# Straight-line code in place of hardware loops on four engines of a two-layer transformer kernel

**Profile.** How to read it: one execution, slowest core, us unless ns; L and a number is a source line. 1 busy time by engine, 2 the same in 40 slices (tenths; PEclk the granted TensorE clock), 3 DMA queues, 4 the chain that set the end, 5 groups by cost and what they waited for, 6 DMA issues and landing times. The chain is left out here.

```text
span 2961.1 us, 85309 instructions
## 1 busy us (share of the span) xinstructions
PE 2793.9 (94%) x26880; PEld 2558.5 (86%) x26880; DVE 2250.9 (76%) x6196; ACT 1860.9 (63%) x6939; POOL 1578.7 (53%) x1816
## 2 busy tenths in 40 slices
PE   6999999899999999998899999999989999999858
PEld 5888888689999999997899999999988888887446
DVE  6988888877777777776877777777768888888725
ACT  5888989755555555555444444444458989898535
POOL 3666666466666666666322222222215666665666
PEclk9999999999999999999999999999999999999979
DMA  6000000010000000000100000000010000000254
GB/s 227 17 20 15 18 14 15 2 63 11 11 11 11 11 11 11 11 11 15 35 11 12 13 11 11 11 11 11 5 47 16 18 14 18 14 18 2 102 158 145
DMA packets 56375, 87.46 MB, mean 30 GB/s; under 512 B 6958, under 2 KB 42799, under 8 KB 55472
## 3 DMA queue, kind: packets, MB, share of 16 engines
q1 hardware_dynamic: 48848, 66.97, 7.2%
q0 software_dynamic: 6528, 16.92, 1.6%
q10 hardware_dynamic: 864, 1.84, 0.2%
HBM read 58.28 MB, written 28.48 MB: 29 GB/s over the span
## 5 line engine op out<-in xcount | busy, mean ns | idle before, releaser
L675 ACT ACTIVATE L_probs<-bank,L_neg_max 128x128 f32<-128x128 f32 x2048 | 716.7, 402 | 123.9 <-DVE L_neg_max L760 123.1
L675 ACT ACTIVATION_READ_ACCUMULATOR L_probs<-bank,L_neg_max 128x1 f32 x2048 | 497.0, 243 | 0.0
L766 DVE COPY L_probsT<-bank 128x512 f32<-128x512 f32 x512 | 341.5, 686 | 111.4 <-PE bank L545 109.5
L1903 ACT ACTIVATE M_inter<-bank 128x512 f32<-128x512 f32 x256 | 153.2, 599 | 388.7 <-PE bank L69 388.7
L67 PE MATMUL bank<-W_hi,M_nT_hi 128*128 128x384 f32 (+1 forms) x1024 | 370.3, 362 | 7.9 <-DVE M_qkv L1488 4.2
L760 DVE TENSOR_REDUCE L_neg_max<-bank 128x4 f32<-128x512 f32 x512 | 327.3, 680 | 29.9 <-PE bank L535 29.8
L69 PE MATMUL bank<-W_lo,M_nT_hi 128*128 128x384 f32 (+1 forms) x1024 | 347.2, 339 | 0.0
L68 PE MATMUL bank<-W_hi,M_nT_lo 128*128 128x384 f32 (+1 forms) x1024 | 346.1, 338 | 0.0
L1970 DVE TENSOR_TENSOR M_inter_lo<-M_inter,M_inter_hi 128x512 fp32r<-128x512 f32 x256 | 187.3, 732 | 174.4 <-ACT M_inter_hi L1904 167.1
L545 PE MATMUL bank<-constants,L_probs 128*128 128x128 f32 x2048 | 303.7, 280 | 12.8 <-ACT L_probs L675 10.7
L67 PE MATMUL bank<-W_hi,M_inter_hi 128*128 128x256 f32 x1024 | 294.4, 288 | 5.6 <-DVE M_inter_lo L1970 3.1
(11 more groups left out here) (342 smaller groups left out, 9018.5 us busy)
## 6 DMA issues: line engine op xcount, KB each, us to landing
L_ctx_in<-in_ctx SPq DMA_DIRECT2D x64, 256.0 KB, 2.6
M_tile<-M_sorted SPq DMA_DIRECT2D x72, 130.0 KB, 2.3
x_all<-in_x SPq DMA_DIRECT2D x8, 1024.0 KB, 10.5
raw_weights<-in_weights SPq DMA_DIRECT2D x2, 4096.0 KB, 15.6
hs<-M_hs SPq DMA_DIRECT2D x64, 128.0 KB, 1.7
M_hs<-hs SPq DMA_DIRECT2D x31, 256.0 KB, 2.6
raw_weights<-in_weights SPq DMA_DIRECT2D x1, 2048.0 KB, 8.0
M_sorted<-M_fill SPq DMA_DIRECT2D x12, 130.0 KB, 2.7
```

The costliest lines, as they stand in the source:

```text
L675: last = act.activation(probs[:, k % UNITS, i, :], score_bank[u][:, i, :], ACT.Exp, bias=neg_max[:, u, i:i + 1], scale=-1.0, accum_out=sum ...
L766: dve.tensor_copy(probsT[:, k % UNITS], pT_ps[k % UNITS]).then_inc(pT_ready, 1)
L1903: act.activation(inter[:, e % 2], up_bank[e % 2], ACT.Gelu).then_inc(M.inter_ready, 1)
```

**Timings so far.**

- median of 3 runs: 2965.93 us
- the profiled execution: its time, its span: 2963.21 us, 2961.1 us
- busy share of the span: TensorE matmul (PE), weight load (PEld): 94%, 86%
- VectorE (DVE), ScalarE (ACT), GpSimd (POOL): 76%, 63%, 53%
- instructions counted: 85309
- first attention, in the trace: about 45 to 560 us
- mixture of attentions: about 600 to 1400 us
- mixture of MLPs: about 1440 to 2210 us
- second attention: about 2225 to 2735 us
- packets of the instruction queues (q8 and q14): 75 with 1.23 MB, 60 with 0.49 MB

**Task.**

```python
x = x + L0_xattn(layernorm(x), ctx)        # 16 heads, three dilated branches, combined by their log-sum-exp
x = x + L0_ffn(layernorm(x))               # see below
x = x + L1_xattn(layernorm(x), ctx)        # 16 heads, causal
x = x + L1_ffn(layernorm(x))               # 8 experts, top-1 routing

def L0_ffn(x):
    n1 = layernorm(x, ln1_w, ln1_b)
    rw = gating(n1, smha_sim, smha_gates)            # weights of 8 experts for each token
    q, k, v = (einsum('btc,ech,bte->bth', n1, w, rw) for w in (q_proj, k_proj, v_proj))
    hs = x + einsum('bth,ehc,bte->btc', causal_attention(q, k, v), o_proj, rw)
    n2 = layernorm(hs, ln2_w, ln2_b)
    rw2 = gating(n2, moe_sim, moe_gates)
    return hs + einsum('btei,eic,bte->btc', gelu(einsum('btc,eci->btei', n2, w1)), w2, rw2)
```

**Patch.**

`pairs` and `parities` get an argument `unrolled`. Where it is true, every step is emitted as straight-line code with integer indices, and there is no loop. It is true for the calls of TensorE, ScalarE, VectorE and GpSimd in both attentions and both mixtures. The calls of SyncE, which starts the transfers, keep their loops. What a step computes, the buffers and the order of the instructions that compute stay as they are.

```diff
-        def pairs(eng, step):
+        def pairs(eng, step, unrolled=False):
+            if unrolled:
+                for p in range(NP):
+                    step(p, p % 2)
+                return
             for p in range(HEAD):
                 step(p, p % 2)
             if NP > HEAD + 4:
...
-                pairs(pe, step)
+                pairs(pe, step, True)
...
-                pairs(act, step)
+                pairs(act, step, True)
...
-                pairs(dve, step)
+                pairs(dve, step, True)
...
-                pairs(pool, step)
+                pairs(pool, step, True)
...
-def parities(eng, count, step, ahead=2, begin=0):
+def parities(eng, count, step, ahead=2, begin=0, unrolled=False):
+    if unrolled:
+        for n in range(begin, count):
+            step(n, n % 2)
+        return
     for n in range(begin, ahead):
         step(n, n % 2)
...
-                parities(pe, NS, step, 4)
+                parities(pe, NS, step, 4, unrolled=True)
...
-                parities(act, NS, step, 4)
+                parities(act, NS, step, 4, unrolled=True)
...
-                parities(dve, NS, step, 4)
+                parities(dve, NS, step, 4, unrolled=True)
...
-                parities(pool, NS, step, 4)
+                parities(pool, NS, step, 4, unrolled=True)
...
-                parities(pe, NP, step)
+                parities(pe, NP, step, unrolled=True)
...
-                parities(act, NP, step)
+                parities(act, NP, step, unrolled=True)
...
-                parities(dve, NP, step)
+                parities(dve, NP, step, unrolled=True)
...
-                parities(pool, NP, step)
+                parities(pool, NP, step, unrolled=True)
```

**Forecast.** TensorE was taken to bound all four stages the diff touches. Gains of 6.6, 7.3 and 5.2 us sum to 19.1 us, and 2965.9 - 19.1 = 2946.8 us, predicted as 2947 us, range 2940 to 2958 us.

**After the run.** Change in run time: -0.65%.

The changed kernel takes 2946.3 us, the median of 4 runs (2945.05 to 2948.37), against 2966.35 us before (2964.82 to 2968.99). The ratio is 0.9935, with a 95% interval of 0.9921 to 0.9950, so about 15 to 23 us are gone.

What follows compares the result with a forecast made beforehand.

Steps and rivals of the forecast that it cites:

- a step of the old tail: All stages: steps already straight-line in the old trace, compared in pace with loop steps; 19.1 us in sum.
- only what a loop costs TensorE itself: Four stages: TensorE bounds them, so only its branch and register work can be won, 19.1 us.
- The closer matmuls of the tail: First attention: matmuls behind the first wait go closer together, 0.62 us for 0.71; a pair takes 0.15 us less.
- the attentions were forecast to give 6.6 us: Both attentions: a pair takes 16.43 us in the loop, 16.28 in the tail; 0.15 us for 18 + 26 pairs.
- The mixture of MLPs was forecast to give 5.2 us: Mixture of MLPs: looped pairs take 24.21 and 24.40 us, tail pairs 24.10; 0.2 us for 26 pairs.
- The mixture of attentions was forecast to give 7.3 us: Mixture of attentions: a step takes 12.43 us in the loop, 12.30 in the tail; 0.13 us for 56 steps.
- The rival, that four straight streams outrun the fetch of their code: 126 looped steps and pairs: 0.35 us stalls cost 44 us, less 19 won, about 2991 us; chance of slower 0.06.
- The alternation of 24.21 and 24.40 us: Mixture of MLPs, looped pairs: the longer one was said to have the branch; tail pairs take 24.10 us.

**Why the time was right and the reason wrong.**

The main cause: in the loops, ScalarE and VectorE work out indices and semaphore thresholds in registers, with instructions that stand between a signal's arrival and the next instruction that computes, so their own signals reach TensorE late. With straight-line code on these two and GpSimd, and TensorE left in its loops, the kernel took 2947.93 us, ratio 0.9938; with the same register instructions put back on the three into straight-line code it took 2967.98 us, ratio 1.000 to before. In the mixture of MLPs this is only a part: put back, the register work costs 0.07 of the 0.19 us a pair; the rest goes with the loops themselves, and which part of a loop it is was not isolated. That GpSimd has no share is not shown, since it was never unrolled alone or left out alone.

- The forecast was 2947 us, and 2946.3 were measured. It compared a step in the loop with a step of the old tail, the last steps of each stage, which were straight-line code before the change already. That comparison was sound, because in the tail all four engines are in straight-line code: it measures the change as a whole, whichever engine pays. So the time came out right although the reason did not.
- The step that failed is the claim that the change can win "only what a loop costs TensorE itself". TensorE was shown as busy for the whole of a window, and I took that for proof that only its own stream could slow it down. With straight-line code on TensorE alone the kernel took 2964.68 us, as before (ratio 0.9998). A branch put back on it alone cost nothing (2947.21 us), nor did its register work (2946.28 us). TensorE did wait in the loops: in the mixture of attentions its weight loads waited 6.2 us in 400 us, 0.19 us a step, for VectorE's running sum of the projections, and 0.4 us after. This didn't show on the matmuls, whose overlapping times filled the gap.
- The closer matmuls of the tail (0.62 us in place of 0.71 for eight) were read as the gain itself. The wider spacing is TensorE's register work: with that work put back on TensorE alone the 0.71 us are back, and a pair still takes 16.27 us; with register work on the three other engines alone eight matmuls take 0.63 us, and a pair takes 16.47 us.
- The sizes of the terms: the attentions were forecast to give 6.6 us and gave 0.147 us for each of 44 pairs, 6.5 us. The mixture of MLPs was forecast to give 5.2 us and gave 0.193 us for 26 pairs, 5.0 us. The mixture of attentions was forecast to give 7.3 us, from one step of the tail at 12.30 us; the steps came out at 12.33 us, which is 0.104 us for each of 56 steps, 5.8 us by the means. Sum: 17.3 us, where the forecast had 19.1.
- The rest of the 20 us between the medians was not traced to anything. The two profiled executions are only 16.9 us apart, 17.5 us of it in the stretches with loops; their parts without loops differ by 3.7 us one way and 4.3 us the other, with TensorE's granted clock (0.98 to 1.00 in the head, 0.88 to 0.84 between the first two stages). Executions of the kernel before lie 4 us apart (2964.82 to 2968.99). So the nearness of the medians to the forecast, 2946.3 to 2947, is in part luck.
- The rival, that four straight streams outrun the fetch of their code, with an assumed stall of 0.35 us a step, didn't come true: the instruction queues move 4.94 MB in place of 1.72, and a pair of the second attention still takes 16.28 us. No run shows a stall of that size.
- The alternation of 24.21 and 24.40 us in the mixture of MLPs was read as a branch. That it goes with a loop holds: with the registers back on the three other engines but no loop on any of the four, the mean was 24.18 us, without the alternation. But unrolling VectorE alone removes all of it (24.09 us a pair), and unrolling TensorE alone leaves it (24.13 and 24.31 us), so it was not TensorE's branch that had to go.

The Trainium skill, page "Perfetto Trace Analysis", section "Per-engine timelines", draws an instruction that the sequencer handles alone as waiting in the sequencer, which reads the next one only when it is done, and one of VectorE or ScalarE as waiting in a queue, with the sequencer free. The trace agrees: 0.20 us from the end of the maximum to the exponential with register instructions between, 0.04 us without. The Trainium skill's page "Advanced Engine Details and Errata", section "Engine Queue Depths", gives TensorE 64 entries and ScalarE and VectorE 8. A deeper queue would let TensorE's sequencer do its register work ahead of time, which fits the 2946.28 us with that work kept; no run here isolates the depth, so this is not shown.

**What to carry to other kernels.**

To price unrolling, compare a step in the loop with a step of the same trace in which all engines run straight-line code; to know which engine to unroll, unroll one at a time, since the engine that is always busy may be the one that pays nothing. Look for register instructions that carry a wait just ahead of a short hand-off: there they are part of the latency, even on an engine that is idle a quarter of the time (VectorE was busy for 76% of the span). Here straight-line code on VectorE alone, one engine of four, gave about half of the gain (2955.7 us, ratio 0.9963 where all four gave 0.9935).

**What was not expected of the hardware.**

- Register work was free on one engine and cost time on others: 36 register instructions for two pairs on TensorE (32 plain and 4 fused, by the trace's records) changed nothing (16.27 us a pair against 16.28); 39 on ScalarE, 43 on VectorE and 16 on GpSimd cost 0.19 us a pair (16.47).
- In straight-line code with register work on the three others a step of the mixture of attentions took 12.48 us, more than in the loops (12.44). It is not every step: the middle one of the 52 took 12.45 us, and ten took 12.55 to 12.83. The reason is open; that this longer code (5.29 MB on the instruction queues, against 4.94) comes late at times was not tested.
- TensorE's straight-line code alone made the attentions a little slower (16.47 us a pair against 16.43), and so did VectorE's (16.46). This too is open; at 0.04 us for 44 pairs it is under 2 us.
